# The last expert loop starts on tiles that the first half of the tokens fills, with six result buffers in place of three

## Chip, core and metric

The kernel runs on one core of a Trainium2 chip. Its time is the device time of one execution in microseconds. In this document PE is TensorE, DVE is VectorE, ACT is ScalarE, POOL is GpSimd and SP is SyncE, whose queue issues most transfers. The core has one SBUF (128 partitions) and eight PSUM banks.

## The reference

Four layers follow one another on x of 8 sequences of 256 tokens, 128 wide (N = 2048 tokens), all in float32. Each layer adds an attention-like block and a feed-forward block, both fed with the same layer norm of x. Only the last layer matters here:

```python
xn = _layernorm(x)
x = x + _L3_attn_ref(xn, W) + _L3_ffn_ref(xn, w_gate, w1, w3, w2)
# attention: scores = q k^T / sqrt(128), softmax over the queries, times v
# feed-forward: 8 experts, hidden size 256, two per token
top_logits, sel = top_k(xt @ w_gate, 2)
probs = softmax(top_logits)
h = silu(xt @ w1[e]) * (xt @ w3[e])
y = h @ w2[e]                      # for the two experts of the token
out = sum over the two of probs * y
```

## The kernel before

Activations are kept with the features on the partitions. The instruction streams of the five engines are written out by hand, and every order between engines is a semaphore: `steps(...)` names the instructions of an engine in their order, and `st.at(name)` is the count that tells that one is done. `meet` is a barrier of PE, ACT and DVE.

**Routing of layer 3.** The 2048 tokens make NTOK = 16 groups of 128 tokens; the first eight are the first half (h = 0), the others the second. `r3_dve_half` finds, for each half, the two experts of a token, counts tokens by expert and places each token in a row of the DRAM table `xg[3]`: expert e owns REGION = 16 tiles of 128 rows, and fills them from the front, first with tokens of the first half, then with those of the second. Two choices by sixteen groups make 32 scatters on POOL (`scatter3`, L884), 16 for each half, all counted on one semaphore, `scattered[3]`. A scattered row holds the 128 features, a number for the token and its weight.

**Table of tiles.** `r3_dve_tiles` works out how many tiles each expert has filled, and from this two small tables: `rtab`, which tile of `xg[3]` the m-th turn of the loop reads, and `etab`, whose expert that is (three packed in a number). The loop always has M3 = 39 turns; surplus ones read an empty tile. The instructions are serial: each waits for the semaphore of the one before it. It stands at the end of `l3_dve`, behind attention.

**Attention of layer 3** runs beside the scatters: for each of eight sequences b, PE makes scores (L2829), DVE their maxima (L2889, L2892), ACT the exponentials (L2873), DVE the scaled values (L2901), PE the product `values` (L2840), DVE the addition to x (L2908). Scores run up to three sequences ahead. In iteration b of the DVE loop stand the maxima of b, the scaled values of b-1 and the addition of b-2; the loop has ten iterations.

**The loop over tiles** (x3). SP waits for `rtab` and for all 32 scatters, then loads a tile of 130x128 words at each turn m into one of four buffers (L1348), from m = 4 on behind the fetch of m-4. PE transposes it (`turn`, L1365). DVE fetches (`fetch`, L1413 to L1417): it copies the expert's first weights, the token numbers with their weights, and the transposed tile. PE runs `first` (L1371, eight matmuls), ACT the Silu (L1404), DVE `hidden` (L1423), PE `second` (L1381), and DVE `result` (L1432, L1433) writes the weighted rows into one of three buffers. POOL scatters that buffer to the DRAM table `yg[3]` (L1356). PE and DVE order their turns so that `first` runs two turns ahead of `second`, and `turn` and `fetch` four. `result` m waits until store m-3 has landed:

```python
k = m % 3
if m >= 3:
    eng.wait_ge(x3_stored[k], 16 * (m // 3))
```

POOL's queue holds first the scatters of L884, then the 39 stores of L1356. After all stores (b3) SP reads `yg[3]` back, DVE adds the two rows of a token, PE transposes them, DVE adds them to x, and SP writes x out.

Of the kernel before, what the change touches and what calls it, by code (L numbers as in the profile page):

```python
# [14 lines left out]
P = 128  # L15
# [14 lines left out]
NTILES = {2: 24, 3: 39}  # L30
MAX_TILES = NTILES[3] + 3
REGION = N // P
ROW_TILES = E * REGION + 1
# [26 lines left out]
        ("code", E), ("lag", P), ("iota_q", P), ("rev_j", 1), ("grp", P), ("token", 2 * NTOK),  # L60
        ("keep_t", P), ("first_slot", E), ("first_row", E), ("tiles", MAX_TILES), ("places", MAX_TILES), ("starts", NTOK), ("keep_h", P // 2)]

# [28 lines left out]
def build(nc, d):  # L91
    ctx = ExitStack()
    with ctx:
# [351 lines left out]
        slots = sb("slots", [P, 2, NTOK], U32)  # L445
        ex = sb("ex", [P, 4, E])
        etab = sb("etab", [1, MAX_TILES // 3], I32)
        selb = sb("selb", [P, NTOK * E], BF16)
# [18 lines left out]
        zeroed = {L: sem(f"zeroed{L}") for L in SLOTS}  # L467
        scattered = {L: sem(f"scattered{L}") for L in SLOTS}
        GOT = {0: work[:, 12544:16640], 2: wa[:, 0:2048], 3: wa[:, 0:4096]}
# [28 lines left out]
        def half_names(h):  # L498
# [6 lines left out]

        tiles_ = ["sum", "sp", "nt", "end", "room", "cmp", "cnt", "rm", "rs", "ra", "rt", "rtab", "min", "pl", "pk",
                  "etab"]
        DVE_R = {
# [117 lines left out]
        def r_dve(L, eng):  # L626
# [67 lines left out]
            else:  # L694
# [7 lines left out]
                did(eng.tensor_reduce(c["nt"], e_t(flat["cumb"]), AX_X, ALU.add), "nt")  # L702
                did(eng.tensor_tensor_scan(c["end"], one8[:, :], c["nt"], 0.0,
                                           ALU.mult, ALU.add), "end")
# [115 lines left out]
        def r3_dve_tiles(eng):  # L820

            st = s["r3_dve"]
            everyone, need, end, room = [ex[:, n, :] for n in range(4)]

            def did(ins, name):
                ins.then_inc(st.sem, 1)
                eng.wait_ge(st.sem, st.at(name))

            def of_tile(ap):

                return ap.rearrange("p (o e) -> p o e", o=1).broadcast_to([1, MAX_TILES, E])

            n = MAX_TILES
            ctmp = tile_ex[0:1, 0:n * E].rearrange("p (t e) -> p t e", e=E)
            exps, row = tile_ex[0:1, n * E:n * (E + 1)], tile_ex[0:1, n * (E + 1):n * (E + 2)]
            begins = flat["cumb"].rearrange("p (e t) -> p e t", t=NTOK)
            did(eng.tensor_tensor(everyone, total(0), total(1), ALU.add), "sum")
            did(eng.tensor_tensor(begins, tab("starts").rearrange("p (o t) -> p o t", o=1).broadcast_to([P, E, NTOK]),
                                  everyone.rearrange("p (e o) -> p e o", o=1).broadcast_to([P, E, NTOK]),
                                  ALU.is_lt), "sp")  # L840
            did(eng.tensor_reduce(need, begins, AX_X, ALU.add), "nt")
            did(eng.tensor_tensor_scan(end, one8[:, :], need, 0.0, ALU.mult, ALU.add), "end")
            did(eng.tensor_scalar(room, need, -1.0, float(REGION), ALU.mult, ALU.add), "room")
            did(eng.tensor_tensor(ctmp, of_tile(end[0:1, :]), tab("tiles", 1).rearrange("p (t o) -> p t o", o=1)
                                  .broadcast_to([1, MAX_TILES, E]), ALU.is_le), "cmp")
            did(eng.tensor_reduce(exps, ctmp, AX_X, ALU.add), "cnt")
            did(eng.tensor_tensor(ctmp, ctmp, of_tile(room[0:1, :]), ALU.mult), "rm")
            did(eng.tensor_reduce(row, ctmp, AX_X, ALU.add), "rs")
            did(eng.tensor_tensor(row, row, tab("tiles", 1), ALU.add), "ra")
            did(eng.tensor_scalar(row, row, float(ROW_TILES - 1), None, ALU.min), "rt")  # L850
            did(eng.tensor_copy(rtab[:, :], row), "rtab")
            did(eng.tensor_scalar(exps, exps, float(E - 1), None, ALU.min), "min")
            did(eng.tensor_tensor(exps, exps, tab("places", 1), ALU.mult), "pl")
            did(eng.tensor_reduce(tile_ex[0:1, 0:n // 3], exps.rearrange("p (t k) -> p t k", k=3), AX_X, ALU.add), "pk")
            did(eng.tensor_copy(etab[:, :], tile_ex[0:1, 0:n // 3]), "etab")

        one8 = sb("one8", [P, E])
        tile_ex = sb("tile_ex", [1, MAX_TILES * (E + 2)])
# [15 lines left out]
        def scatter3(eng):  # L874

            dv, ac = s["r3_dve"], s["r3_act"]
            eng.wait_ge(zeroed[3], 16 * ZEROS[3])
            for h in range(2):
                eng.wait_ge(ac.sem, ac.at(f"c{3 * h + 2}"))
                for k in range(2):  # L880
                    eng.wait_ge(dv.sem, dv.at(f"g{k + 1}_{h}"))
                    eng.wait_ge(dv.sem, dv.at(f"w{k + 1}t_{h}"))
                    for t in range(h * HALF, (h + 1) * HALF):
                        eng.indirect_dma_start(xg[3], bass.IndirectOffsetOnAxis(ap=slots[:, k, t:t + 1], axis=0),  # L884
                                               xt[3][k][:, t, :], None, bounds_check=SLOTS[3] - 1,
                                               oob_is_err=False).then_inc(scattered[3], 16)

# [385 lines left out]
        def l0_dve(eng):  # L1273
# [16 lines left out]
            for n in range(SF_EARLY, NSF):  # L1290
# [5 lines left out]
                if n in SUM_AT:  # L1296
# [22 lines left out]
        x_to = {2: [wb[:, 5444 + k:5445 + k].bitcast(U32) for k in range(3)],  # L1319
                3: [work[:, 18968 + k:18969 + k].bitcast(U32) for k in range(3)]}  # L1320
        G3_BANK, T_BANK, Y_BANK = [1, 2, 3], [0, 6, 7], [4, 5]
# [6 lines left out]
        x3_loaded = [sem(f"x3_loaded{k}") for k in range(4)]  # L1328
        x3_stored = [sem(f"x3_stored{k}") for k in range(3)]

# [75 lines left out]
        def x3_dve(eng):  # L1406
# [19 lines left out]
            def result(m):  # L1426

                k = m % 3
# [1449 lines left out]
        def l3_dve(eng):  # L2878
# [4 lines left out]
            for b in range(B + 2):  # L2883
# [20 lines left out]
                if b >= 2:  # L2904
# [147 lines left out]
def tables():  # L3052
# [128 lines left out]
```

## Time and profile before

| what | us |
|---|---|
| median of 3 runs | 817.62 (817.06 to 819.06) |
| profiled execution, its own time | 820.39 |
| its span | 818.4 |
| PE busy / DVE / ACT / POOL | 715.8 / 421.0 / 313.7 / 204.8 |

The span is that of the instructions of one execution; starts are given in microseconds from its beginning. Busy time of an engine leaves out its waits. "Idle before, releaser" tells how long an engine stood idle ahead of an instruction, and what ended the wait. The granted clock is that of TensorE, as a share of 2.4 GHz.

### The profile page before, as it was taken

Reading aid. Unit: us, or ns where it says so; the run is one execution under the profiler, and the core shown is the slowest. Engines: PE = TensorE matmul, PEld = TensorE weight load, DVE = VectorE, ACT = ScalarE, POOL = GpSimd, SP = SyncE. Lnnn points to the kernel's source line nnn. Section 1 sums busy time; section 2 is a strip of 40 time slices with the busy share of each in tenths; the row PEclk is TensorE's granted clock in tenths of the full one; section 3 lists DMA queues with packets and bytes.
Section 4 is the critical chain, followed back from the end, with each engine's and each line's share of the span. In section 5 each row is a group of like instructions: output and inputs, shape, how many; then the busy total and the mean of one; then the engine's idle time right before and its main releaser. Section 6 shows DMA issues by size and latency. Waiting matters only on the chain.

```text
span 818.4 us, 13727 instructions
## 1 busy us (share of the span) xinstructions
PE 715.8 (87%) x4929; PEld 440.9 (54%) x4929; DVE 421.0 (51%) x1100; ACT 313.7 (38%) x643; POOL 204.8 (25%) x253
## 2 busy tenths in 40 slices
PE   5999899797899999999999988979999987629993
PEld 2544577343344444444577654747676635519882
DVE  1667354335322020442587643836676578718883
ACT  4342333523653232412467656432323455302220
POOL 0177000473200000000000001632222225734561
PEclk9999999999899999999999899979999999859996
DMA  9980200128977040102266009686667110112224
GB/s 346 417 187 27 65 13 27 52 50 80 251 193 135 25 85 19 33 20 56 48 109 112 4 3 386 176 193 104 117 119 129 19 52 27 53 50 61 78 67 160
DMA packets 83825, 84.82 MB, mean 104 GB/s; under 512 B 8409, under 2 KB 78066, under 8 KB 82824
## 3 DMA queue, kind: packets, MB, share of 16 engines
q1 hardware_dynamic: 77936, 73.34, 34.9%
q0 software_dynamic: 5824, 10.62, 6.4%
q8 instruction: 40, 0.66, 0.4%
q14 instruction: 25, 0.20, 0.1%
HBM read 53.58 MB, written 31.91 MB: 104 GB/s over the span
## 4 chain that ended last, share of the span: by engine, by line
PE 61%; DMA 11%; ACT 7%; DVE 6%; issue 6%; SPq 4%; POOL 4%; DVEq 0%; POOLq 0%; ACTq 0%
PE ps L1729 14%; DMA work<-xg 6%; SPq L2381 3%; PE ps L1022 3%; PE ps L1037 3%; POOL xg L884 3%; PE ps L1038 3%; PE ps L1134 2%; PE ps L1148 2%; PE ps L1136 2%; DMA yg<-work 2%; PE ps L1371 2%; PE ps L1816 2%; PE ps L1765 2%; PE ps L1796 2%
## 5 line engine op out<-in xcount | busy, mean ns | idle before, releaser
L1729 PE MATMUL ps<-work,wb 128*128 128x512 f32 x256 | 113.0, 595 | 0.0
L1729 PEld LDWEIGHTS ps<-work,wb 128*128 128x128 f32 x256 | 47.7, 190 | 56.1 <-issue 55.8
L870 POOL DMA_INDIRECT xg<-work,slots x48 | 51.7, 1077 | 58.8 <-DVE work L679 35.5
L1976 ACT ACTIVATE work<-ps,cols 128x512 f32<-128x512 f32 x32 | 22.0, 687 | 94.1 <-PE ps L1729 94.1
L2627 ACT ACTIVATE work<-ps,work 128x128 f32<-128x128 f32 x96 | 27.4, 368 | 77.1 <-PE ps L2484 77.1
L895 POOL DMA_INDIRECT work<-yg,slots x32 | 32.8, 1024 | 80.5 <-DMA yg<-work 71.0
L1356 POOL DMA_INDIRECT yg<-work x39 | 38.2, 979 | 40.0 <-DVE work L1433 26.5
L2717 DVE TENSOR_TENSOR work<-ps,wb 128x512 f32<-128x512 f32 x64 | 42.1, 682 | 11.8 <-PE ps L2507 11.4
L1371 PE MATMUL ps<-work 128*128 128x128 f32 x312 | 45.5, 292 | 2.7 <-DVE work L1417 2.5
L2011 ACT ACTIVATE work<-ps 128x1024 f32<-128x1024 f32 x32 | 32.8, 1025 | 31.9 <-PE ps L1774 31.9
L2453 POOL DMA_INDIRECT yg<-work,wb x24 | 23.4, 976 | 81.7 <-DVE work L2708 81.7
L1371 PEld LDWEIGHTS ps<-work 128*128 128x128 f32 x312 | 39.9, 200 | 6.7 <-DVE work L1417 5.7
L2039 DVE SCALAR_TENSOR_TENSOR work<-ps,cols,work 128x512 f32<-128x512 f32 x16 | 11.7, 749 | 58.5 <-ACT work L1965 46.3
L2060 DVE TENSOR_REDUCE work<-ps 128x4 f32<-128x512 f32 x32 | 22.1, 692 | 37.3 <-PE ps L1774 37.3
L2065 DVE TENSOR_REDUCE work<-ps 128x2 f32<-128x512 f32 x64 | 41.0, 682 | 0.4 <-PE ps L1774 0.4
L1404 ACT ACTIVATE work<-ps 128x256 f32<-128x256 f32 x39 | 15.0, 385 | 66.3 <-PE ps L1371 66.3
L3008 POOL DMA_DIRECT2D work<-in_rows x1 | 0.5, 507 | 154.4 <-ACT work L1518 154.4
L1051 ACT ACTIVATE work<-ps 128x512 f32<-128x512 f32 x32 | 19.0, 597 | 45.8 <-PE ps L1037 43.8
L1037 PE MATMUL ps<-xn,wa 128*128 128x512 f32 x64 | 33.5, 604 | 1.9 <-DVE work L1060 1.4
L884 POOL DMA_INDIRECT xg<-work,slots x32 | 31.4, 982 | 12.6 <-issue 9.1
L1038 PE MATMUL ps<-xn,wa 128*128 128x512 f32 x64 | 33.3, 603 | 0.0
L1022 PE MATMUL ps<-work,wa 128*128 128x512 f32 x64 | 31.9, 607 | 0.0
(380 smaller groups left out, 1555.7 us busy)
## 6 DMA issues: line engine op xcount, KB each, us to landing
wa<-in_w SPq DMA_DIRECT2D x1, 7680.0 KB, 22.4
xg<-work SPq DMA_DIRECT2D x3, 2145.0 KB, 24.1
wa<-in_w SPq DMA_DIRECT2D x1, 6144.0 KB, 18.6
work<-parts_k SPq DMA_DIRECT2D x30, 192.0 KB
work<-parts_r SPq DMA_DIRECT2D x24, 192.0 KB
wa<-parts_q SPq DMA_DIRECT2D x18, 192.0 KB
wa<-parts_k SPq DMA_DIRECT2D x18, 192.0 KB
parts_k<-work SPq DMA_DIRECT2D x24, 128.0 KB, 3.0
```

The source lines that it names most:

```text
L870: eng.indirect_dma_start(xg[L], bass.IndirectOffsetOnAxis(ap=slots[:, k, t:t + 1], axis=0), rows, None, bounds_check=SLOTS[L] - 1, oob_is_ ...
L884: eng.indirect_dma_start(xg[3], bass.IndirectOffsetOnAxis(ap=slots[:, k, t:t + 1], axis=0), xt[3][k][:, t, :], None, bounds_check=SLOTS[3] ...
L895: eng.indirect_dma_start(GOT[0][:, k * N + t * P:k * N + (t + 1) * P], None, yg[0], bass.IndirectOffsetOnAxis(ap=slots[:, k, t:t + 1], axi ...
L1022: eng.matmul(bank(SF_BANK), sf_w[SF_COL[n]][2], sf_h[n % 3], start=unit_first(n), stop=unit_last(n))\
L1037: eng.matmul(bank(n % 2), sf_w[SF_COL[n]][0], tile(xn, i), start=True, stop=True).then_inc(st.sem, 1)
L1038: eng.matmul(bank(2 + n % 2), sf_w[SF_COL[n]][1], tile(xn, i), start=True, stop=True).then_inc(st.sem, 1)
L1356: eng.indirect_dma_start(yg[3], bass.IndirectOffsetOnAxis(ap=x_to[3][k], axis=0), x_out[3][k], None, bounds_check=2 * N - 1, oob_is_err=Fa ...
L1371: mm = eng.matmul(ps[:, G3_BANK[m % 3], n * P:(n + 1) * P], x_w[3][m % 3][:, n * P:(n + 1) * P], x_T[3][m % 3], start=True, stop=True)
L1729: mm = eng.matmul(bank(H_BANK[o]), tern[nm][:, k * 512 + o * P:k * 512 + (o + 1) * P], src[k], start=(k == 0), stop=(k == 3))
L2011: eng.activation(pt0[u % 2].rearrange("p (j c q) -> p c j q", j=4, c=2), ps[:, 3:5, :].rearrange("p c (j q) -> p c j q", j=4), ACT.Exp)\
L2065: eng.tensor_reduce(nmx[b % 2][:, at:at + 5:4], ps[:, n, :].rearrange("p (h k) -> p h k", h=2), AX_X, ALU.max, negate=True).then_inc(st.se ...
L2717: eng.tensor_tensor(aT[g % 3], bank(S2_BANK[g % 2]), decay[:, n % 4 * T:(n % 4 + 1) * T], ALU.mult)\
```

## The change

The table of tiles is worked out inside attention, after iteration b = 5 of DVE's loop. Its segments are no longer 8 but 16: first the tiles of each expert that the first half of the tokens fills completely, then all others of each expert. 2048 rows of the first half over 8 experts fill at least FIRST3 = 9 tiles. SP starts loading when the 16 scatters of the first half have landed, and waits for those of the second half ahead of turn 9. The result buffers become six, in `xn`. The constant tables gain 17 columns.

```diff
+FIRST3 = -(-(N - E * (P - 1)) // P)
...
-        scattered = {L: sem(f"scattered{L}") for L in SLOTS}
+        scattered = {L: sem(f"scattered{L}") for L in (0, 2)}
+        half_scattered = [sem(f"half_scattered{h}") for h in range(2)]
...
+            lots, end, jump = [seg[:, n, 0:2 * E] for n in range(3)]
+            begin = seg[:, 3, :]
+            full, rest = lots[:, 0:E], lots[:, E:2 * E]
...
+            def tiles_in(rows, out, names):
+                did(eng.tensor_tensor(begins, tab("starts").rearrange("p (o t) -> p o t", o=1)
+                                      .broadcast_to([P, E, NTOK]),
+                                      rows.rearrange("p (e o) -> p e o", o=1).broadcast_to([P, E, NTOK]),
+                                      ALU.is_lt), names[0])
+                did(eng.tensor_reduce(out, begins, AX_X, ALU.add), names[1])
...
             did(eng.tensor_tensor(everyone, total(0), total(1), ALU.add), "sum")
+            tiles_in(everyone, need, ("sp", "nt"))
+            did(eng.tensor_scalar(own, total(0), 1.0 - P, None, ALU.add), "own")
+            tiles_in(own, full, ("spf", "full"))
+            did(eng.tensor_tensor(rest, need, full, ALU.subtract), "rest")
+            did(eng.tensor_tensor_scan(end, one8[:, :], lots, 0.0, ALU.mult, ALU.add), "end")
+            did(eng.tensor_copy(begin, tab("regions")), "at")
+            did(eng.tensor_tensor(begin[:, E:2 * E], begin[:, E:2 * E], full, ALU.add), "atr")
+            did(eng.tensor_tensor(jump, begin[:, 1:2 * E + 1], begin[:, 0:2 * E], ALU.subtract), "jump")
+            did(eng.tensor_tensor(jump, jump, lots, ALU.subtract), "jumped")
-            did(eng.tensor_scalar(room, need, -1.0, float(REGION), ALU.mult, ALU.add), "room")
...
-                                  .broadcast_to([1, MAX_TILES, E]), ALU.is_le), "cmp")
+                                  .broadcast_to([1, MAX_TILES, 2 * E]), ALU.is_le), "cmp")
             did(eng.tensor_reduce(exps, ctmp, AX_X, ALU.add), "cnt")
-            did(eng.tensor_tensor(ctmp, ctmp, of_tile(room[0:1, :]), ALU.mult), "rm")
+            did(eng.tensor_tensor(ctmp, ctmp, of_tile(jump[0:1, :]), ALU.mult), "rm")
             did(eng.tensor_reduce(row, ctmp, AX_X, ALU.add), "rs")
...
-            did(eng.tensor_scalar(exps, exps, float(E - 1), None, ALU.min), "min")
+            did(eng.tensor_scalar(exps, exps, float(2 * E - 1), None, ALU.min), "min")
+            did(eng.tensor_scalar(row, exps, float(E), float(E), ALU.is_ge, ALU.mult), "later")
+            did(eng.tensor_tensor(exps, exps, row, ALU.subtract), "which")
...
-                                               oob_is_err=False).then_inc(scattered[3], 16)
+                                               oob_is_err=False).then_inc(half_scattered[h], 16)
...
-            for k in range(3):
-                eng.wait_ge(x3_stored[k], 16 * (M3 // 3))
+            for k in range(NOUT3):
+                eng.wait_ge(x3_stored[k], 16 * len(range(k, M3, NOUT3)))
...
+        NOUT3 = 6
-                 3: [work[:, 19072 + k * P:19072 + (k + 1) * P] for k in range(3)]}
+                 3: [xn[:, k * P:(k + 1) * P] for k in range(NOUT3)]}
...
-            eng.wait_ge(scattered[3], 16 * NTOK * CH[3])
             for m in range(M3):
+                if m == 0:
+                    eng.wait_ge(half_scattered[0], 16 * NTOK)
+                if m == FIRST3:
+                    eng.wait_ge(half_scattered[1], 16 * NTOK)
...
-                k = m % 3
-                if m >= 3:
-                    eng.wait_ge(x3_stored[k], 16 * (m // 3))
+                k = m % NOUT3
+                if m >= NOUT3:
+                    eng.wait_ge(x3_stored[k], 16 * (m // NOUT3))
...
-            r3_dve_tiles(eng)
+                if b == 5:
+                    r3_dve_tiles(eng)
             meet("dve", eng)
...
+    t["regions"] = np.tile(np.append(np.arange(2 * E) % E, E) * REGION, (P, 1))
```

## Rows read from the trace of the kernel before

**Rows 1.** Busy time by stretches: PE, PEld, DVE, ACT, POOL, clock, DMA, GB/s

```profile
716.00:726.00 10.00, 0.00 (x0) 0.00 (x0) 0.00 (x0) 1.26 (x1) 7.34 (x8) 0.50 0.14 47
```

**Rows 2.** Timeline of POOL: start, us, line, operation, [idle before, releaser]

```profile
703.95 0.98 POOL L884 DMA_INDIRECT xg<-work,slots  x1 [0.30 <-issue]
...
763.48 0.98 POOL L1356 DMA_INDIRECT yg<-work  x1 [0.30 <-issue]
```

**Rows 3.** Chain that ended last, at the loop's start: start, us, what

```profile
724.49 2.30 DMA xg<-work,slots
...
727.86 0.36 SPq L1348
...
730.14 3.16 DMA work<-xg
```

**Rows 4.** Timeline of PE, attention and loop

```profile
698.11 1.91 PE L2840 MATMUL ps<-work 128*128 128x256 f32 x4
...
709.40 1.13 PE L2840 MATMUL ps<-work 128*128 128x256 f32 x4 [0.15 <-DVE work L2901]
...
733.62 1.92 PE L1371 MATMUL ps<-work 128*128 128x128 f32 x8
...
738.45 0.61 PE L1381 MATMUL ps<-wa,work 128*128 x4
...
746.60 0.27 PE L1365 MATMUL ps<-tabs,work 128*128 128x128 f32 x1
...
774.05 1.16 PE L1371 MATMUL ps<-work 128*128 128x128 f32 x8
...
778.84 1.16 PE L1371 MATMUL ps<-work 128*128 128x128 f32 x8
```

**Rows 5.** Timeline of DVE, end of attention and table of tiles

```profile
704.70 0.69 DVE L2889 TENSOR_REDUCE work<-ps 128x2 f32<-128x512 f32 x1
...
710.57 0.42 DVE L2908 TENSOR_TENSOR x<-x,ps 128x256 f32<-128x256 f32 x1 [0.86 <-PE ps L2840]
710.90 0.17 DVE L837 TENSOR_TENSOR ex<-work 128x8 f32<-128x8 f32 x1
711.10 0.29 DVE L838 TENSOR_TENSOR work<-tabs,ex 128x128 f32<-128x128 f32 x1
...
712.16 0.50 DVE L844 TENSOR_TENSOR tile_ex<-ex,tabs 1x336 f32<-1x336 f32 x1
...
714.71 0.17 DVE L851 CAST rtab<-tile_ex 1x42 int32<-1x42 f32 x1
...
715.68 0.16 DVE L855 CAST etab<-tile_ex 1x14 int32<-1x14 f32 x1
```

**Rows 6.** Busy time by stretches, around the changes of the clock

```profile
713.00:714.00 1.00, 0.00 (x0) 0.00 (x0) 0.93 (x3) 0.00 (x0) 0.92 (x1) 0.99 0.20 67
...
737.00:738.00 1.00, 1.00 (x7) 1.00 (x6) 0.09 (x1) 0.39 (x1) 0.00 (x0) 0.56 0.11 9
```

**Rows 7.** Reading the experts (L1333) on DVE's queue: min/median/max ns, first and last start

```profile
L1333 DVEq SEQ_ASSERT  x13: 23/23/23, 716.6 to 793.0; - x13
```

**Rows 8.** Timeline of DVE: fetch(0), result 0 and result 36

```profile
730.45 0.43 DVE L1413 COPY work<-wa 128x512 f32 x1 [14.61 <-PE ps L1365]
...
730.87 0.28 DVE L1417 COPY work<-ps 128x128 f32<-128x128 f32 x1
...
739.46 0.34 DVE L1433 TENSOR_SCALAR work<-ps,work 128x128 f32<-128x128 f32 x1
...
798.98 0.34 DVE L1433 TENSOR_SCALAR work<-ps,work 128x128 f32<-128x128 f32 x1
```

**Rows 9.** Chain that ended last: result stores, from issue to landing

```profile
763.48 4.11 DMA yg<-work
...
802.66 2.09 DMA yg<-work
```

**Rows 10.** Waits from 739 to 804.8 us: total us, times, longest

```profile
DVE work L1432 <- DMA yg<-work: 2.0, 3, 1.0
```

More of the change, by code:

```diff
@@ L60 @@
         ("code", E), ("lag", P), ("iota_q", P), ("rev_j", 1), ("grp", P), ("token", 2 * NTOK),
-        ("keep_t", P), ("first_slot", E), ("first_row", E), ("tiles", MAX_TILES), ("places", MAX_TILES), ("starts", NTOK), ("keep_h", P // 2)]
+        ("keep_t", P), ("first_slot", E), ("first_row", E), ("tiles", MAX_TILES), ("places", MAX_TILES), ("starts", NTOK), ("keep_h", P // 2), ("regions", 2 * E + 1)]
 def offsets(items):
@@ L446, in build @@
         ex = sb("ex", [P, 4, E])
+        seg = work[:, 19072:19072 + 4 * (2 * E + 1)].rearrange("p (n e) -> p n e", n=4)
         etab = sb("etab", [1, MAX_TILES // 3], I32)
@@ L504, in half_names @@
             return begin + [f"{n}_{h}" for n in first] + middle + [f"{n}_{h}" for n in then]
-        tiles_ = ["sum", "sp", "nt", "end", "room", "cmp", "cnt", "rm", "rs", "ra", "rt", "rtab", "min", "pl", "pk",
-                  "etab"]
+        tiles_ = ["sum", "sp", "nt", "own", "spf", "full", "rest", "end", "at", "atr", "jump", "jumped", "cmp", "cnt",
+                  "rm", "rs", "ra", "rt", "rtab", "min", "later", "which", "pl", "pk", "etab"]
         DVE_R = {
@@ L702, in r_dve @@
                 did(eng.tensor_reduce(c["nt"], e_t(flat["cumb"]), AX_X, ALU.add), "nt")
-                did(eng.tensor_tensor_scan(c["end"], one8[:, :], c["nt"], 0.0,
+                did(eng.tensor_tensor_scan(c["end"], one8[:, 0:E], c["nt"], 0.0,
                                            ALU.mult, ALU.add), "end")
@@ L822, in r3_dve_tiles @@
             st = s["r3_dve"]
-            everyone, need, end, room = [ex[:, n, :] for n in range(4)]
+            everyone, need, own = [ex[:, n, :] for n in range(3)]
+            lots, end, jump = [seg[:, n, 0:2 * E] for n in range(3)]
+            begin = seg[:, 3, :]
+            full, rest = lots[:, 0:E], lots[:, E:2 * E]
             def did(ins, name):
@@ L829, in of_tile @@
             def of_tile(ap):
-                return ap.rearrange("p (o e) -> p o e", o=1).broadcast_to([1, MAX_TILES, E])
+                return ap.rearrange("p (o e) -> p o e", o=1).broadcast_to([1, MAX_TILES, 2 * E])
+            def tiles_in(rows, out, names):
[4 more added lines that the diff above has]
+                did(eng.tensor_reduce(out, begins, AX_X, ALU.add), names[1])
@@ L833, in r3_dve_tiles @@
             n = MAX_TILES
-            ctmp = tile_ex[0:1, 0:n * E].rearrange("p (t e) -> p t e", e=E)
-            exps, row = tile_ex[0:1, n * E:n * (E + 1)], tile_ex[0:1, n * (E + 1):n * (E + 2)]
+            room = work[0:1, 10240:10240 + n * (2 * E + 2)]
+            assert n * (2 * E + 2) <= 6 * P
+            ctmp = room[0:1, 0:n * 2 * E].rearrange("p (t e) -> p t e", e=2 * E)
+            exps, row = [room[0:1, n * (2 * E + m):n * (2 * E + m + 1)] for m in range(2)]
             begins = flat["cumb"].rearrange("p (e t) -> p e t", t=NTOK)
@@ L837, in r3_dve_tiles @@
             did(eng.tensor_tensor(everyone, total(0), total(1), ALU.add), "sum")
[L838 to L842, printed above, removed]
@@ L851, in r3_dve_tiles @@
             did(eng.tensor_copy(rtab[:, :], row), "rtab")
-            did(eng.tensor_scalar(exps, exps, float(E - 1), None, ALU.min), "min")
+            did(eng.tensor_scalar(exps, exps, float(2 * E - 1), None, ALU.min), "min")
+            did(eng.tensor_scalar(row, exps, float(E), float(E), ALU.is_ge, ALU.mult), "later")
+            did(eng.tensor_tensor(exps, exps, row, ALU.subtract), "which")
             did(eng.tensor_tensor(exps, exps, tab("places", 1), ALU.mult), "pl")
-            did(eng.tensor_reduce(tile_ex[0:1, 0:n // 3], exps.rearrange("p (t k) -> p t k", k=3), AX_X, ALU.add), "pk")
-            did(eng.tensor_copy(etab[:, :], tile_ex[0:1, 0:n // 3]), "etab")
-        one8 = sb("one8", [P, E])
+            did(eng.tensor_reduce(row[0:1, 0:n // 3], exps.rearrange("p (t k) -> p t k", k=3), AX_X, ALU.add), "pk")
+            did(eng.tensor_copy(etab[:, :], row[0:1, 0:n // 3]), "etab")
+        one8 = sb("one8", [P, 2 * E])
         tile_ex = sb("tile_ex", [1, MAX_TILES * (E + 2)])
@@ L1319, in build @@
         x_to = {2: [wb[:, 5444 + k:5445 + k].bitcast(U32) for k in range(3)],
-                3: [work[:, 18968 + k:18969 + k].bitcast(U32) for k in range(3)]}
+                3: [work[:, 18968 + k:18969 + k].bitcast(U32) for k in range(NOUT3)]}
         G3_BANK, T_BANK, Y_BANK = [1, 2, 3], [0, 6, 7], [4, 5]
@@ L1328, in build @@
         x3_loaded = [sem(f"x3_loaded{k}") for k in range(4)]
-        x3_stored = [sem(f"x3_stored{k}") for k in range(3)]
+        x3_stored = [sem(f"x3_stored{k}") for k in range(NOUT3)]
         def experts_of(eng, j):
@@ L1426, in result @@
             def result(m):
-                k = m % 3
-                if m >= 3:
-                    eng.wait_ge(x3_stored[k], 16 * (m // 3))
+                k = m % NOUT3
+                if m >= NOUT3:
+                    eng.wait_ge(x3_stored[k], 16 * (m // NOUT3))
                 eng.wait_ge(pe.sem, pe.at(f"y{m}"))
```

## The prediction

> **What bounds the kernel now.** I read the page first, then the busy time by stretches, the chain that ended last from 690 us on, the timelines of POOL, DVE and PE around the hand-over from attention to the expert loop, and last the waits inside that loop. TensorE is nearly always busy, with one large hole: from 716 to 726 us PE and DVE do nothing, POOL alone works [rows 1]. The 32 scatters of L884 run back to back on POOL, 0.98 us busy and 0.30 between; the sixteenth, which completes the first half of the tokens, starts at 703.95 [rows 2], and sixteen pitches of 1.284 later the thirty-second starts at 724.49 and lands after 2.30, at 726.79. SP's first tile load goes out 1.07 us later, at 727.86; the third takes 3.16 us, to 733.30 [rows 3]. The first expert matmuls start at 733.62 [rows 4]. DVE ended attention at 710.99 and the table of tiles at 715.84 [rows 5], so 17.8 us lie between DVE's last work and the first expert matmul, and what ends them is the wait for all 32 scatters, of which a tile that the first half fills needs 16.
>
> **Part 1: the table moves into attention and grows.** Now it takes 710.90 to 715.84, 4.94 us, with rtab written 3.98 us in [rows 5]. It is 16 instructions in a strict sequence, each 0.03 us longer in pitch than its duration. New ones, by the nearest shapes: own, rest, at, atr, jump and jumped (six of 128x8 to 128x17, 0.17+0.03 each), less room that goes (0.20): +1.00; spf and full (128x128, 0.29+0.03 each): +0.64; four operations on 1x672 for 1x336: 128x8 takes 0.17 and 1x336 takes 0.50, so 1.0 ns an element, +0.34 each, +1.35 together; later and which, +0.4 by the same slope. Sum +3.4: the block takes 8.4 us, and rtab is there after 3.98+1.00+0.64+1.35 = 7.0.
>
> It starts where iteration b = 5 ends, and L2889 of b = 6 started at 704.70 [rows 5]; so rtab is written at 711.7 and the block ends at 713.1. Queued behind it on DVE are the maxima of sequences 6 and 7, the scaled values of 5 to 7 and four additions to x: 704.70 to 710.99 now, 6.3 us. ACT waits for them with the exponentials of 6 and 7, PE with values(5) to values(7). None of that has cover: the end of attention moves by the whole block. PE has nothing to do between its scores for sequence 7 and values(5), which is most of the block. The granted clock read 0.99 from 713 to 714 and then fell to the lower of its two levels (0.50, 1.2 GHz), 3.5 us after PE's last matmul had ended at 710.53; from 737 to 738 it read 0.56, so it was back at 2.4 GHz from 737.9 on, 4.3 us after dense work began at 733.62 [rows 1, 4, 6]. So I take values(5) to (7) at the lower clock, 1.91 us each as at 698.11 and not 1.13 as at 709.40 [rows 4], which makes them the chain instead of DVE: between 0 and 1.6 us more, taken as 0.9. Attention ends at 713.1+6.3+0.9 = 720.3 in place of 710.99.
>
> **Part 2: loads start at rtab and the first half.** The sixteenth scatter lands at 703.95+2.30 = 706.25, before rtab; so rtab is the later of the two waits. The first load is issued at 711.7+1.07 = 712.8, the others about 1.15 apart [rows 3], and the slowest of four lands by 716.3+3.2 = 719.5, under attention. What is late next is attention itself. After the meeting at 720.3 DVE needs 0.8 us for the first turn's experts (block end at 715.84, its assertion at 716.6 [rows 7]) and 0.70 for the first fetch (730.45 to 731.15 [rows 8]); the transposes lie beside it. First expert matmul: 721.8, against 733.62. From there to the first result now takes 6.18 us (to 739.80 [rows 8]), mostly at the lower clock: second(0) started at 738.45, 4.83 after first(0). At the higher clock three first() of 1.16 and one transpose of 0.27 make 3.75, 1.1 less [rows 4]. Since PE works from about 714.8 to 720.3, the clock is likely to be up for part of it: 5.5 us, with 5.1 and 6.2 as ends. First result at 727.3 instead of 739.80: **12.5 us gained**, ends 11.0 and 13.5.
>
> **Part 3: second half and result stores.** The second scatters stay where they are on POOL, done at 726.79. SP waits for them before load 9, but that load also waits for fetch(5), which follows result(1), some 2.3 us behind the first result: 729.6. turn(9) runs 6.8 us behind the first result (746.60 against 739.80 [rows 4, 8]), so at 734.1. Counting back 3.2 for a slow load and 1.07 for issue, the landing may be as late as 729.8: 3 us of slack. The result stores come behind the second scatters in POOL's queue, whose last one is over at 725.5, before the first result. They add nothing.
>
> At this place a rule speaks against the change. The rows first: a fetch copy of 128x512 takes 0.43 us (under one element per ns), and beside such copies the store at 763.48 was 0.98 long with 0.30 ahead of it, as the scatters beside attention; but it landed after 4.11 us, and the last store, at 802.66 with DVE quiet, after 2.09 [rows 2, 8, 9]. The Trainium skill (SBUF — State Buffer, section "SBUF: two separate sides") says that a VectorE copy in a two-port mode locks GpSimd out of its port, so that descriptors for GpSimd's DMAs are not written meanwhile. By the rows' issue times the sum is unchanged; by the rule the last four or five scatters, which would now run beside the fetches, slip. As a price from rows: 0.43 for each of five and 2.0 more to land are 4.2, which is 1.2 beyond the slack.
>
> **Part 4: six buffers.** Result m waits for store m-3 now and for store m-6 then. DVE's waits on stores sum to 2.0 us in three pieces, the longest, 1.0, at the very last result [rows 10]; this last one is covered by POOL, which had three stores to issue behind result 36 and did so by 802.66 [rows 9]. So 1.0 us is direct. The knock-on is bounded from PE's rhythm: three tiles without a stall take 4.79 us (774.05 to 778.84 [rows 4]), so the twelve turns from result 0 to result 36 need 57.5, and took 739.80 to 799.32 = 59.5 [rows 8]. The gain is between 1.0 and 2.0; I take 1.6, as one late result delays several fetches. Three more semaphore waits on SP before the final read cost about 0.1. From result 36 on the tail stays as it is. xn as the home of the buffers is free after the projections of attention, and the 17 extra table columns load long before they are used: nothing.
>
> **Sum.** 12.5 + 1.6 - 0.1 = 14.0 us less. Against the profiled execution (span 818.4, its own time 820.39) that gives a span of 804.4 and 806.4; this execution stood 2.8 above the median of 817.62, to which the same difference is applied: **803.6 us**.
>
> **Rivals.**
> - A. The start comes earlier, but the stall in attention and a clock that stays low cost more than I take, or the stores' stalls were not the cause of the uneven rhythm. Gain 11.0 + 0 to 0.5: about 11, 806.5. For it: all three engines wait on each other there. Chance 0.14.
> - B. Tile 9 comes late: the second half slips past the slack, by the mechanism above or by loads and scatters sharing the DMA engines. Beyond the 1.2 us each further slip counts in full; with the landing 5 to 8 us late the gain is 12.0 to 9, 805.6 to 808.6. Against it: loads and stores ran side by side through the whole loop without PE once waiting for a load after the first three. Chance 0.07.
> - C. All ends good: clock up at once, 13.5 + 2.0: 15.5, 802.1. Chance 0.10.
> - D. Slower than before. POOL becomes the loop's bound: it would have 39 stores from 725.5 on, where it now starts the last one at 802.66 [rows 9]. Were each to hold the queue for over 2.0 us, the kernel would be slower; at 2.2 it is 8 us slower, 825. Back-to-back pitches of 1.28 in the loop [rows 2] speak against it. Chance 0.02.
> - E. No change: the wait on the first half turns out as late as that on all. The sixteenth scatter would have to land 14 us later than rows say. Chance 0.02.
>
> **How the numbers follow.** My forecast holds 0.65, with its own range 802.3 to 805.3. A, B and C are taken in as far as they are probable: 801.8 to 807.3 for 8 in 10. Differences of 0.3%, 2.5 us, are what a measurement here can tell from none. Faster: 0.65+0.14+0.07+0.10 = 0.96; within: 0.02; slower: 0.02.
>
> **What would show it.** In the profile after: the table's block about 8.4 us long, starting near 704.7; DVE's last addition to x near 720.3; SP's first tile load near 712.8, none of the first four waited for by PE; first expert matmul near 721.8, first result near 727.3; POOL with no 15 us gap, its first store right after the last scatter; load 9 not waited for by turn(9); no wait of L1432's successor on a store; result 36 some 58 us behind result 0. I am wrong if attention ends after 722, if PE stalls before turn(9), or if the loop's rhythm gets longer than 4.9 us per three tiles.

## The result and the profile after

The changed kernel takes 795.93 us in the median of four runs (793.66 to 797.89), the kernel before, beside it on the same chip, 817.51 (817.06 to 819.06): 21.6 us less, a ratio of 0.9746 (95% interval 0.9718 to 0.9773). The prediction was 803.6 us; the time lies below its range of 801.8 to 807.3. The profiled execution has a span of 791.6 us and a time of its own of 793.66. Line numbers are those of the changed kernel: the scatters of L884 are L905 now, the first tile load is L1373, `turn` L1390, `first` L1396, the result stores L1381.

I read the hand-over first. DVE's timeline, the table of tiles and the ends of attention and of the first results:

```profile
691.33 0.16 DVE L853 TENSOR_TENSOR ex<-work 128x8 f32<-128x8 f32 x1
...
694.28 0.85 DVE L863 TENSOR_TENSOR work<-work,tabs 1x672 f32<-1x672 f32 x1
695.16 0.84 DVE L865 TENSOR_REDUCE work<-work 1x42 f32<-1x672 f32 x1
696.03 0.85 DVE L866 TENSOR_TENSOR work<-work 1x672 f32<-1x672 f32 x1
...
698.29 0.17 DVE L870 CAST rtab<-work 1x42 int32<-1x42 f32 x1
...
699.81 0.16 DVE L876 CAST etab<-work 1x14 int32<-1x14 f32 x1
...
707.00 0.42 DVE L2933 TENSOR_TENSOR x<-x,ps 128x256 f32<-128x256 f32 x1 [0.98 <-PE ps L2865]
...
714.77 0.34 DVE L1458 TENSOR_SCALAR xn<-ps,work 128x128 f32<-128x128 f32 x1
```

PE's timeline over the same stretch, and the transpose of tile 9, the first that needs the second half:

```profile
701.70 5.27 PE L2865 MATMUL ps<-work 128*128 128x256 f32 x12 [8.57 <-DVE work L2926]
707.57 0.52 PE L1390 MATMUL ps<-tabs,work 128*128 128x128 f32 x3 [0.61 <-DVEq L155]
709.23 1.46 PE L1396 MATMUL ps<-work 128*128 128x128 f32 x8 [1.13 <-DVE work L1442]
...
721.89 0.27 PE L1390 MATMUL ps<-tabs,work 128*128 128x128 f32 x1
```

POOL's timeline, two scatters beside the table, the last scatter and the first result store; then SP's first four loads:

```profile
694.47 1.51 POOL L905 DMA_INDIRECT xg<-work,slots  x1 [0.30 <-issue]
696.29 1.45 POOL L905 DMA_INDIRECT xg<-work,slots  x1 [0.30 <-issue]
...
712.20 0.98 POOL L905 DMA_INDIRECT xg<-work,slots  x1 [0.30 <-issue]
715.89 0.98 POOL L1381 DMA_INDIRECT yg<-xn,work  x1 [2.71 <-DVE xn L1458]
```

```profile
699.49 3.73 SPq L1373 DMA_DIRECT2D work<-xg  x4
```

The table's block takes 8.6 us (691.33 to 699.97), `rtab` is written 7.1 into it, no transpose waits for a load, and tile 9 is transposed 7.4 us after the second half has landed (at 712.20 + 2.3 = 714.5, with the landing time of [rows 3]; an estimate). The 10 us in which POOL alone worked [rows 1] are gone; the price stands in PE's row, 8.57 us idle inside attention.

All of this lies some 13 us earlier in the span than where the prediction put it: the first scatter of layer 3 starts at 671.3, before at 684.6. That is ahead of every instruction that the diff touches. So I split the span there:

| us | before | after | gained | predicted |
|---|---|---|---|---|
| start to first scatter of layer 3 | 684.6 | 671.3 | 13.3 | 0 |
| first scatter to first expert matmul | 49.0 | 37.9 | 11.1 | 11.8 |
| first scatter to the end of result 0 (holds the row above) | 55.2 | 43.8 | 11.4 | 12.5 |
| result 0 to result 36 | 59.5 | 57.2 | 2.3 | 1.6 |
| from there to the end | 19.1 | 19.3 | -0.2 | -0.1 |
| **layer 3, sum** | 133.8 | 120.3 | **13.5** | **14.0** |

Layer 3 gained nearly what I had forecast for it; something else, upstream, brought about as much again in this pair of profiles. To find it I read the waits in layer 2's expert loop (515 to 655 us; columns: total us, times, longest). Before:

```profile
PE ps L2476 <- DMA work<-xg: 8.9, 7, 3.5
```

After:

```profile
PE ps L2501 <- DMA work<-xg: 3.7, 3, 2.9
```

The chain that ended last, from 595 to 640 us, shows it from the other side. Before (shares of the stretch by line, then pieces with start, us, what):

```profile
by line: DMA work<-xg 61.7%; SPq L2381 25.9%; PE ps L2526 6.3%; PE ps L2507 6.0%; PE ps L2476 2.9%; issue 2.1%; PE ps L2493 1.4%
...
604.65 6.33 DMA work<-xg
...
616.88 7.77 DMA work<-xg
...
630.55 7.20 DMA work<-xg
```

After:

```profile
605.77 6.36 DMA work<-xg
...
619.02 5.54 DMA work<-xg
```

Before, loads bound that stretch; after, they are shorter and PE takes over after 624.6. The code of that loop is the same in both. What is not the same is where its tensors lie: the constant table `tabs` stands early in SBUF and grew by 17 columns of 4 bytes, which with rounding moves every tensor behind it by 64 bytes. `work`, into which the loads go, began 64 bytes beyond a multiple of 128 and begins on one now.

Two kinds of load go into `work` here. The tile loads that PE waits for (`work<-xg`) have rows of 129 words, 516 bytes. On the same SP queue stand 48 larger ones, `work<-parts_r` and `work<-parts_k` (L2381 before, L2406 after; 192 KB each), all in rows of 512 bytes, whose issues are the 25.9% in the chain above; their buffers begin at multiples of 512 bytes from the start of `work`.

### The profile page after: what moved, and what is told of

Same layout as the page of the kernel before. It is cut to its first block, busy times and chain, and to the rows that moved or that the text cites. A ratio compares the mean times of both kernels' runs of the same rounds, so it can differ in the third digit from the quotient of the medians.

```text
span 791.6 us, 13735 instructions
## 1 busy us (share of the span) xinstructions
PE 710.9 (90%) x4929; PEld 437.3 (55%) x4929; DVE 424.2 (54%) x1109; ACT 313.6 (40%) x643; POOL 205.9 (26%) x253
## 4 chain that ended last, share of the span: by engine, by line
PE 73%; DVE 9%; ACT 7%; DMA 4%; issue 3%; SPq 2%; DVEq 1%; POOL 0%; POOLq 0%; ACTq 0%
PE ps L1754 14%; PE ps L1396 4%; PE ps L1043 3%; PE ps L1058 3%; PE ps L1059 3%; DMA work<-xg 2%; PE ps L1169 2%; PE ps L1157 2%; PE ps L1155 2%; PE ps L2551 2%; PE ps L2518 2%; PE ps L1841 2%; PE ps L1821 2%; PE ps L1790 2%; PE ps L2532 2%
## 5 line engine op out<-in xcount | busy, mean ns | idle before, releaser
L1396 PE MATMUL ps<-work 128*128 128x128 f32 x312 | 45.2, 290 | 1.7 <-DVE work L1442 1.4
L1381 POOL DMA_INDIRECT yg<-xn,work x39 | 38.2, 978 | 25.3 <-issue 17.4
L1396 PEld LDWEIGHTS ps<-work 128*128 128x128 f32 x312 | 39.3, 198 | 5.8 <-DVE work L1442 4.7
L1072 ACT ACTIVATE work<-ps 128x512 f32<-128x512 f32 x32 | 19.0, 596 | 45.8 <-PE ps L1058 43.9
L905 POOL DMA_INDIRECT xg<-work,slots x32 | 32.5, 1014 | 12.6 <-issue 9.1
L1203 DVE TENSOR_TENSOR work<-work,ps 128x320 f32<-128x320 f32 x32 | 15.6, 487 | 30.9 <-PE ps L1157 29.0
## 6 DMA issues: line engine op xcount, KB each, us to landing
xg<-work SPq DMA_DIRECT2D x3, 2145.0 KB, 22.8
```

The lines of the kernel that those rows point to most:

```text
L1396: mm = eng.matmul(ps[:, G3_BANK[m % 3], n * P:(n + 1) * P], x_w[3][m % 3][:, n * P:(n + 1) * P], x_T[3][m % 3], start=True, stop=True)
```

## The experiments

Three theories of the upstream part: it comes from the **place**, the 64 bytes; it comes somehow with the new **order** of layer 3; or it is the **draw** of one execution. Every run is given as median, ratio to the kernel before on the same chip with its 95% interval, then from its profile the start of layer 3's first scatter and the rest from there ("segment"). The kernel before had medians of 815.2, 816.2, 816.6 and 816.4 in the four series; its single runs reached from 810.8 to 827.6. The differences in microseconds are those of medians. The ratio is formed otherwise and can differ from theirs by some tenths of a per cent, so both are given.

**1. The move alone, on the kernel before.** `sbuf_moved` gives `tabs` 17 columns that nothing uses or loads; `dram_moved` lengthens only its source in DRAM.

```diff
-        tabs = sb("tabs", [P, TAB_N])
+        tabs = sb("tabs", [P, TAB_N + 17])
...
-            eng.dma_start(tabs[:, 2 * P:], d["tabs"][:, 2 * P:]).then_inc(ld_small, 16)
+            eng.dma_start(tabs[:, 2 * P:TAB_N], d["tabs"][:, 2 * P:]).then_inc(ld_small, 16)
```

> The kernel before, with 17 unused columns at the end of the constant tables in SBUF alone, so that every tensor allocated behind them lies 64 bytes further, as in the changed kernel; tiles, buffers and waits are those of before. Theory P (place): the 13.3 us by which the changed kernel reaches layer 3 earlier come from where its SBUF tensors lie; then this run takes 804 to 810. Theory O (order alone): the time follows from the new order, and places are nothing; then 817.5 within 1.5. Theory D (DRAM): the place of the DRAM tensors does it; then 817.5 too.

> The kernel before, with 17 unused columns in the DRAM input of the constant tables alone, which are not loaded: DRAM tensors behind it move, SBUF stays. Theory D: 804 to 810. Theory P: 817.5 within 1.5. Theory O: 817.5.

| kernel | median | ratio | first scatter | segment |
|---|---|---|---|---|
| `sbuf_moved` | 811.82 | 0.9956 (0.9922 to 0.999) | 674.5 | 134.3 |
| `dram_moved` | 818.26 | 1.0042 (1.0001 to 1.0082) | 684.1 | 132.7 |

The place in SBUF moves the front part and leaves the segment alone; the source in DRAM brings no gain. But the 3.4 us in the time of `sbuf_moved` are well short of the 13.3 for which theory P had been written down, and its 811.82 lies in neither bracket (804 to 810, or 817.5 within 1.5).

**2. The change at the old places.** `regions` is not loaded but made by three small operations from `tiles`, so that `tabs` keeps its size.

```diff
-            did(eng.tensor_copy(begin, tab("regions")), "at")
+            for a, e, name in ((0, E, "at"), (E, E, "at2")):
+                did(eng.tensor_scalar(begin[:, a:a + e], tab("tiles")[:, 0:e], float(REGION), None, ALU.mult), name)
+            did(eng.tensor_scalar(begin[:, 2 * E:2 * E + 1], tab("tiles")[:, E:E + 1], float(REGION), None,
+                                  ALU.mult), "at3")
```

> The changed kernel with constant tables as wide as before: the 17 starts of the regions are computed from an existing table by three small operations in place of one copy (0.4 us more in the block). All large SBUF tensors and DRAM inputs lie as before. Theory P or D: the upstream gain is gone and only the predicted one is left, 14 us less 0.4: 803 to 806. Theory O: 796 to 797, as the changed kernel.

`old_places` came out inside the range of P or D, but its four runs spread from 799.0 to 808.6. It was run again in two later series, and so was the changed kernel:

> The changed kernel at the old places once more. The order and the buffers alone: 14 us under before of this call by the prediction, 12.5 to 15; the remainder of the 18.8 to 21.6 us of the whole change is the place. If the place is nothing, 18 to 21.

> The changed kernel once more, to stand on the same chip as the next ones. Theory P (the prediction's 14 us in layer 3 plus some 4 us upstream from the place of the SBUF tensors): 16 to 20 us under the kernel before of the same call. Theory O2 (order and buffers bring over 20 us): 20 to 23 under it.

> The changed kernel beside the others of this call. If order, buffers and place add up to the whole, it is 16 to 20 us under before, and as far under the one at the old places as the shift of 64 bytes was under before in the calls so far, 3.4 to 5.6 and up to 8.

> The changed kernel at the old places, on the same chip as the changed kernel itself: 11 to 13 us under before, 4 to 8 over the changed kernel. If the two are within 2 us of each other, the place is nothing to the changed kernel.

| kernel | median | ratio | first scatter | segment |
|---|---|---|---|---|
| `old_places` | 802.90 | 0.9847 (0.9778 to 0.9915) | 678.4 | 118.6 |
| `old_places_again` | 805.62 | 0.9853 (0.9804 to 0.9902) | 680.7 | 121.7 |
| `old_places_third` | 805.28 | 0.9857 (0.9805 to 0.991) | 684.1 | 122.8 |
| `after_again` | 797.41 | 0.9767 (0.9712 to 0.9822) | 674.9 | 120.2 |
| `after_third` | 796.96 | 0.9776 (0.9726 to 0.9826) | 675.7 | 119.0 |

So order and buffers alone gave 12.3, 11.0 and 11.1 us (the 11.0 is less than the 12.5 that I expected at least); with the move it is 18.8 and 19.4. The last pair of one series, `after_third` and `old_places_third`, lies 8.3 us apart. The 21.6 of the first comparison is more than either repeat gave, but the interval of its ratio reaches down to 18.6. The order alone does not bring the upstream part; the place does.

**3. Which distance, and which tensor.** `sbuf_128` and `sbuf_448` move by 128 and 448 bytes (32 and 112 columns in the diff above); `sbuf_64_again` repeats the 64. `work_only` puts 16 words ahead of `work` alone; `weights_only` moves the weight tensors by 64 bytes and `work` by 512.

```diff
         wb = sb("wb", [P, 5632])
+        sb("gap", [P, 16])
         work = sb("work", [P, 19968])
```

> The kernel before with its SBUF tensors behind the constant tables 128 bytes further, which leaves them 64 beyond a multiple of 128. If the multiple of 128 counts, 512-byte packets take 43 to 44 ns in the mean as before, and the time is that of before within 2 us. If a shift of any kind helps, 39 to 40 ns and 3 us less.

> The kernel before with its SBUF tensors behind the constant tables 448 bytes further, which begins them at a multiple of 512 bytes (before: 64 beyond one). If what counts is whether a 512-byte row begins on a multiple of 128 bytes, 512-byte packets take 39 to 40 ns in the mean as in the run with 64 bytes more, and the time is that run's, 3 to 4 us under before. If a multiple of 512 counts, the packets are shorter still, under 38 ns. If neither, 43 to 44 ns and no change.

> The kernel before with the 64 bytes of the changed kernel once more, beside the others of this call. Theory P: 3 to 6 us under before, first scatter of layer 3 at 675 to 678. If it was noise, within 1.5 us of before.

> The kernel before with only the large working tensor (work) 64 bytes further; the weight tensors stay. If the transfers to and from work carry the effect of the place, 3 to 6 us under before, and 512-byte packets near 40 ns in the mean. If the weight tensors carry it (a part of the packed rows of layer 1 lies there), 0 to 2 us.

> The kernel before with the two weight tensors 64 bytes further and work 512 bytes further, which leaves work 64 beyond a multiple of 128. The complement of the run above: 0 to 2 us under before if work carries the effect, 3 to 6 if the weight tensors do.

The table also has two counts from the traces' packet records: the mean time of all 44672 packets of 512 bytes, and that of the 18432 among them which lie in the stretch of layer 2's loop (from ScalarE's 401st instruction to its 541st, without its waits on semaphores and its drains). Those 18432 are the 48 loads of `parts_r` and `parts_k` into `work`, 384 packets each.

| kernel | `work` begins | median | ratio | first scatter | segment | all packets, ns | those in layer 2's loop, ns | PE's load waits there, us |
|---|---|---|---|---|---|---|---|---|
| before | 64 beyond a multiple of 128 | (its own series) | 1 | 684.6 | 133.8 | 43.3 | 45.6 | 8.9 |
| `sbuf_128` | the same | 819.43 | 1.0037 (1.0003 to 1.007) | 684.7 | 133.2 | 45.1 | 47.1 | 7.9 |
| `weights_only` | the same | 818.94 | 1.0025 (0.999 to 1.0059) | 686.8 | 133.9 | 42.0 | 45.3 | 6.5 |
| `sbuf_64_again` | multiple of 128 | 810.98 | 0.9896 (0.9847 to 0.9944) | 677.9 | 134.1 | 40.3 | 41.8 | 4.7 |
| `work_only` | multiple of 128 | 810.93 | 0.9937 (0.9908 to 0.9967) | 675.4 | 134.6 | 41.6 | 41.7 | 4.4 |
| `sbuf_448` | multiple of 512 | 808.42 | 0.9887 (0.9834 to 0.9939) | 672.9 | 133.7 | 38.6 | 39.3 | 3.0 |

A shift that keeps the remainder gives nothing: `sbuf_128` and `weights_only` stand 2.8 and 2.6 us above the kernel before, a little outside what I had expected of both. One to a multiple of 128 gives 3.4, 5.6 and 5.5 us by medians (3.6, 8.5 and 5.1 by ratios), one to a multiple of 512 gives 7.8 (9.2). The packets are shorter still on a multiple of 512; in the times its interval overlaps those on a multiple of 128, so a further gain is not shown. `work` carries the gain: the intervals of `work_only` and `weights_only` do not overlap. The mean of all packets hardly tells these two apart (41.6 and 42.0), since many packets outside layer 2 go into the weight tensors. In layer 2's loop the packets part by the place of `work` in every profile: 45.3 to 47.1 ns in all eight with the old remainder, 40.9 to 42.4 in all eight on a multiple of 128, 39.3 and 40.3 in the two on a multiple of 512. In `sbuf_448` no load of a tile is left in the chain of layer 2's loop (555 to 640 us):

```profile
by line: PE ps L2493 24.3%; PE ps L2526 21.9%; PE ps L2507 19.4%; PE ps L2484 15.6%; DVE work L2717 5.0%; issue 3.7%; PE ps L2476 2.7%; PE ps L2522 1.9%; DVE work L2699 1.7%; DVE wb L2698 1.1%; DVEq L2693 1.0%; DVEq L2697 0.6%; DVE work L26
```

Against the draw, all profiles together: in the eight with the old remainder the first scatter starts at 683.3 in the mean (678.4 to 686.8), in the eight on a multiple of 128 at 675.1 (671.3 to 677.9), in the two on a multiple of 512 at 672.9 and 670.1. The first two groups do not overlap, though only 0.5 us lies between them.

**4. The order's parts.** `wait_all` is the changed kernel, but the first load waits for both halves. `six_alone` is the kernel before with six result buffers in `xn`.

```diff
-                if m == FIRST3:
+                if m == 0:
                     eng.wait_ge(half_scattered[1], 16 * NTOK)
```

```diff
+        NOUT3 = 6
...
-                 3: [work[:, 19072 + k * P:19072 + (k + 1) * P] for k in range(3)]}
+                 3: [xn[:, k * P:(k + 1) * P] for k in range(NOUT3)]}
...
-                k = m % 3
-                if m >= 3:
-                    eng.wait_ge(x3_stored[k], 16 * (m // 3))
+                k = m % NOUT3
+                if m >= NOUT3:
+                    eng.wait_ge(x3_stored[k], 16 * (m // NOUT3))
```

> The changed kernel, but its first load waits for all 32 scatters, as before; table, places and six buffers stay. Prediction: the loop starts some 12 us later than in the changed kernel, first expert matmul about 9 us behind the start of the last scatter as before, 12 us more in all. Rival: the start is set by something else that comes soon after, and less than 8 us are lost.

> The kernel before with six result buffers in xn and nothing else of the change. By the prediction 1.0 to 2.0 us less and 0.1 more for the three waits: 815.5 to 816.6. Rival: the uneven rhythm of the loop does not come from the stores, 817.3 to 817.6.

`wait_all`: 807.66, 0.9881 (0.9825 to 0.9938), 10.2 us above the changed kernel of its series; first scatter 673.8, segment 131.4, 11.2 above. Its chain has the scatters, their landing and a load back in it, as [rows 3] had:

```profile
714.41 0.30 issue
714.72 2.29 DMA xg<-work,slots
...
718.09 0.36 SPq L1373
...
720.38 3.05 DMA work<-xg
723.48 0.48 PE ps L1390
```

So the earlier start is worth 11.2 of the 13.5 (12 were expected). Against the kernel before, 2.4 are left, and the loop from result 0 to result 36 has 2.3 of them (57.2 for 59.5). `six_alone`: 818.97, 1.0021 (0.9989 to 1.0054), segment 130.7; no wait on a store is left in its loop. From the first result to the last the loop takes 60.8 us in the mean of all eight profiles with three buffers (60.2 to 61.5) and 58.9 in nine with six (58.8 to 59.1; `spread_512` below is left out, since its loop waits for a load): 1.9 us. Its total time does not show that gain; the interval admits one of 0.9 us at most, and neither of the two expectations holds.

**5. The table in pieces.** The 25 instructions need not stand in one block. `spread` issues 5, 5, 4, 3, 3 and the last 5 of them at the ends of iterations 0 to 5; each piece is a list of calls that are held back. `spread_512` adds columns to `tabs` so that `work` begins on a multiple of 512.

```diff
-                if b == 5:
-                    r3_dve_tiles(eng)
+                go(PIECES.get(b, 0))
```

with `PIECES = {0: 5, 1: 5, 2: 4, 3: 3, 4: 3, 5: 99}`, and `go(n)` issuing the next n instructions, each with its wait.

> The changed kernel with the 25 instructions of the table spread over iterations 0 to 5 of attention in lots of 5, 5, 4, 3, 3 and the rest, so that PE never stands idle for 8.6 us. If the block costs attention its whole length plus the lower clock, this gives back 2 to 3 us: attention some 25 us long instead of 27.7 from the first maximum to the last addition. Rival: DVE is the bound throughout, 0 to 1 us.

> The changed kernel with the table spread over attention and with 96 unused columns behind the constant tables in SBUF, so that the SBUF tensors behind begin at multiples of 512 bytes. If the place is worth 7.8 us against before's place and about 4 against that of the changed kernel, this is 3 to 5 us under the spread one, 25 to 27 under before of this call. If the place's worth shrinks once the expert loop no longer waits, 22 to 24.

`spread`: 793.94, 0.9698 (0.9641 to 0.9755), segment 115.9; attention takes 23.7 us (27.7 in the changed kernel, 18.0 before). `spread_512`: 793.87, 0.9711 (0.9668 to 0.9755), segment 115.3. Both segments are some 4 us shorter than those of the changed kernel (119.0 to 120.3). In total time `spread` is 3.5 us below the changed kernel of its series, with intervals that overlap. The 3 to 5 us that `spread_512` was to lie under `spread` did not come: it is 22.8 us below the kernel before of its series, in the rival's range of 22 to 24. These two are the fastest of the kernels that I ran, and not told apart from each other. `spread_512` also shows that the slack at the loop's start is used up: one transpose there waits 0.31 us for its load.

## Why the prediction was wrong

**The step that failed** is the last sentence of part 4: "the 17 extra table columns load long before they are used: nothing". I priced the columns as a transfer. What they did was to move `work`, by 64 bytes, from a place where the 512-byte packets in layer 2's loop take 45.3 to 47.1 ns in the mean to one where they take 40.9 to 42.4. That brought 3.4 to 5.6 us on the kernel before and, in the one pair of a series, 8.3 on the changed one. It pays above all in layer 2's loop, where PE's waits on tile loads fell by 3.8 us (7.9 in the mean of eight profiles, 4.1 of eight). The packets of the tile loads themselves, 516 bytes each, shortened less: 45.9 ns in the mean of eight profiles, 43.8 of eight. That a tile comes earlier mainly because the 512-byte loads ahead of it on its queue are over sooner is argued from these numbers, not tested by a run. Without the move the change gave 11.0 to 12.3 us; taken off 817.5 that is 805 to 807, inside the stated range. I had left the profile of everything ahead of 690 us unread, since no changed instruction lies there.

How far the shown cause reaches: over the two groups of eight profiles ScalarE's 41st instruction lies 1.3 us apart (45.2 and 43.9), its 301st 1.1 (423.4 and 422.3), its 401st 3.3 (515.7 and 512.4), its 541st 8.2 (665.9 and 657.7). So 4.9 us arise in layer 2's loop, where the waits account for 3.8, and 2.2 between 423 and 516 us. In that second stretch six of the eight profiles with the old remainder show PE idle for 1.5 us near 450, in layer 1's attention; here in the kernel before:

```profile
451.42 0.21 PE L1774 MATMUL ps<-bft 128*32 128x64 bf16 x1 [1.49 <-issue]
```

In five of them the granted clock then reads 0.50 for 3.4 or 6.8 us (from 451.2 in the kernel before). In the ten profiles with `work` on a multiple of 128 that idle time is at most 0.64 us, and none has the low clock there. The profile does not name what PE waited for, so the link to the place is not shown for this part. In the one pair of profiles at the top the gap is 13.3; 3.3 of it lie in the first 25 us, where PE's granted clock was low in one execution and not in the other, and in other runs it fell either way. That part is the draw of an execution, and so may be the 1.3 us between the groups at the 41st instruction. Why a start address matters to a packet no run shows.

**The hand-over** (12.5 forecast, 11.4 measured): right in mechanism, each term a little short. Attention ended 9.7 us later than before and not 9.3; from there to the first expert matmul 1.8 and not 1.5; from that to the first result 5.88 and not 5.5. The sum of the instructions held (8.6 for 8.4, `rtab` at 7.1 for 7.0; 1x672 took 0.85, 1.0 ns an element put it at 0.84). Busy times and the granted clock (after DVE, ACT, POOL) from 705 to 720 us say the rest:

```profile
705.00:710.00 5.00, 3.26 (x15) 2.37 (x14) 2.37 (x9) 1.28 (x1) 3.78 (x5) 0.84 0.17 53
710.00:714.00 4.00, 4.00 (x24) 4.00 (x23) 1.90 (x8) 0.82 (x3) 2.57 (x3) 0.58 0.40 105
714.00:720.00 6.00, 6.00 (x53) 5.64 (x52) 5.29 (x22) 1.48 (x4) 2.93 (x3) 1.00 0.19 54
```

PE's 8.57 us of idling inside attention were followed by a clock of mostly 1.2 GHz from 710 to 714, just when the first three tiles run; of the 0.7 us that I had taken off the old 6.18 for a clock that is partly up, 0.3 came. In `spread_512`, whose clock read 1.00 from 700 to 708 us, the same stretch from first matmul to first result took 4.3 us, below the 5.1 that I had as its least. The idling is not the whole of it: in `spread`, without that hole, the stretch took 5.9 as well. What decides the clock there stays open.

**Second half and stores** (nothing forecast, nothing measured): counted as in the prediction, back from turn 9 at 721.89 by 3.2 and 1.07, the second half could have landed as late as 717.6; it landed at 714.5, so the slack was 3.1 us where I had 3. The first store followed the last scatter behind 2.71 us of idling.

The weighed rule did act, but not at the size and place that I had priced. In this profile no scatter began inside a fetch copy, and those from 705.78 on took 0.98. The two that began inside the 1x672 `tensor_tensor` operations took 1.51 and 1.45. In `after_again` a scatter did begin inside a fetch copy, and took 1.11:

```profile
712.24 0.43 DVE L1438 COPY work<-wa 128x512 f32 x1 [1.05 <-PE ps L1390]
```

```profile
712.40 1.11 POOL L905 DMA_INDIRECT xg<-work,slots  x1 [0.30 <-issue]
```

All 14 scatters of layer 3 that took 1.08 us or more, in eight profiles, began inside such a copy or a `tensor_tensor` with two SBUF inputs, and every one ended 0.85 to 0.86 us after that operation had ended. One that began before the operation kept its 0.98. The Trainium skill (SBUF — State Buffer, section "SBUF: two separate sides") names both kinds of operation, also one with two SBUF inputs; these traces agree for both. The price on POOL is what is left of the operation when the scatter begins, less some 0.12 us: 1.0 us in all in the profiled execution, and nothing in the end. My 4.2 us had charged a whole copy for each of five scatters and 2.0 to land.

**Buffers** (1.6 forecast): 2.3 in the pair of profiles, 1.9 over all of them. In the total time of the kernel before it can't be seen.

**Rivals.** B, D and E did not come: tile 9 was not waited for, the loop with its stores got no slower (57.2 us for 59.5), and `wait_all` shows that the wait for all 32 scatters costs 11.2 us of segment. A, a gain of about 11, is not ruled out as to its size. The segment gained 13.5 in the scored pair, and the buffers 1.9 over all profiles, which A put at 0 to 0.5; but in total time the changed kernel at the old places gained 11.0 to 12.3, where 13.6 was forecast (14.0 less 0.4 for its three small operations). C's time of 802.1 was passed, but not by what C named. The bound of 2.5 us for a difference that can be told from none was too tight: it rested on three runs, and the kernel before spread over 16 us in one later series.

## What to carry to other kernels

A diff has one more part than its instructions: what it allocates. When a tensor grows, list the start addresses of all behind it, modulo 128 and 512, and ask which loads go there and whether a loop waits for them. To judge a change of order, first undo the shift of the places or split the span at the first changed instruction; here that separates some 12 us from 19 to 21. And a serial block put into a loop in which engines take turns costs its whole length (attention grew by 9.7 us for a block of 8.6); cut into pieces it costs about three fifths of that (5.7).

## What the runs showed of the hardware

- The start address of the SBUF side matters for 512-byte packets. In layer 2's loop, where all of them go into `work`, they took 45.3 to 47.1 ns in the mean at 64 beyond a multiple of 128 (eight profiles), 40.9 to 42.4 at 128 beyond a multiple of 512 (eight profiles), and 39.3 and 40.3 on a multiple of 512. The Trainium skill (DMA: Bandwidth & Descriptors, section "How a descriptor splits into AXI transactions") says that a descriptor which doesn't start on a multiple of 256 bytes is charged for the bytes from the multiple below. The gain at 512 agrees with it; the gain from 64 to 128 does not, since 128 beyond a multiple of 256 should be the dearer of the two. Here the measurement decides.
- A scatter on POOL that began inside a `tensor_tensor` with two SBUF inputs, or inside a 128x512 copy from SBUF to SBUF, ended 0.85 to 0.86 us after that operation, where it takes 0.98 alone: up to 1.52 us beside 1x672 (0.85 us), 1.11 and 1.16 beside the copy (0.43 us). Additions with an input in PSUM (128x256, `x<-x,ps`) left the scatters that began inside them at 0.98.
- PE's clock at the start differs between executions of one and the same program. The changed kernel from 18 to 25 us (busy times by engine, then the granted clock), in its first and in its third profile:

```profile
18.00:25.00 7.00, 6.75 (x39) 5.14 (x40) 3.93 (x16) 4.78 (x9) 0.00 (x0) 1.00 1.27 426
```

```profile
18.00:25.00 7.00, 6.64 (x32) 6.67 (x33) 1.39 (x7) 3.24 (x5) 0.00 (x0) 0.56 1.21 420
```

ScalarE's 21st instruction starts 3.0 us later in the second (26.9 for 24.0), and that lag stays (3.0 at the 41st, 46.0 for 43.0).
